# Dummy matmuls, the second normalisation and the order inside a half of gate and value in an expert and ternary feed-forward kernel

## The diff under test

The dummies at the register loads are doubled, and groups of 2 to 8 dummies are put ahead of six places. The coefficients of pair 0 go ahead of rstd of pair 1 on GpSimd. Statistics, rstd and normalisation of pairs 2 and 3 are spread over the tile loop, with their shift on GpSimd and both tiles normalised on ScalarE. The third weight matrix is quantised in another order. The transposed activations of the feed-forward part go to banks 0 and 1 instead of 7, so that the output alternates between banks 6 and 7 from the first tile; activations and coefficients are signalled by semaphores of their own. Inside a half of gate and value, both bias matmuls come first, then the gate's, then the value's, and each of gate and value has its own semaphore. The diff, with most of its context cut:

```diff
@@ -168,8 +168,7 @@
         last_hidt_ps = [bank[1 + i][:, 0:256].bitcast(F16).rearrange("p (k t) -> p k t", k=KH // 2) for i in range(2)]
-        qt_ps = bank[7][:, 0:256].bitcast(F16).rearrange("p (j k t) -> p j k t", j=2, k=KD)
-        ct_ps = bank[7][:, 256:384].bitcast(BF16).rearrange("p (j t) -> p j t", j=2)
+        ct_ps = bank[0][:, 256:384].bitcast(BF16).rearrange("p (j t) -> p j t", j=2)
         o_banks = [bank[6][:, 0:D], bank[7][:, 0:D]]
@@ -230,7 +229,10 @@
         qt_made = sem("qt_made")
-        gv_done = sem("gv_done")
+        ct_done = sem("ct_done")
+        ct_made = sem("ct_made")
+        g_done = sem("g_done")
+        v_done = sem("v_done")
         gate_made = sem("gate_made")
@@ -258,8 +260,11 @@
...
-            return o_banks[j % 2 if j >= 3 else 0]
+            return o_banks[j % 2]
+        def qt_ps(b):
+            return bank[0 if b else 1][:, 0:256].bitcast(F16).rearrange("p (j k t) -> p j k t", j=2, k=KD)
@@ -338,6 +343,13 @@
...
+            def make_shift2(b):
+                pool.wait_ge(rstd2_made, b + 1)
+                for t in range(2 * b, 2 * b + 2):
+                    last = pool.tensor_scalar(shift2[:, t:t + 1], mean_var2[:, t, 0:1], rstd2[:, t:t + 1], -1.0,
+                                              ALU.mult, ALU.mult)
+                last.then_inc(shift2_made, 1)
@@ -396,23 +408,23 @@
             make_rstd2(0)
-            make_rstd2(1)
             pool.wait_ge(gamma_made, 6)
             coefficients(0)
+            make_rstd2(1)
             coefficients(1)
-            make_rstd2(2)
-            make_rstd2(3)
             make_x1b(0)
             for j in range(TILES):
+                if j < 2:
+                    make_rstd2(2 + j)
+                    make_shift2(2 + j)
                 if j < LAST:
                                        ALU.mult, ALU.add).then_inc(hid_rounded, 1)
-                if j == 1:
-                    coefficients(2)
-                    coefficients(3)
+                if j in (1, 2):
+                    coefficients(1 + j)
                 if j < 6:
@@ -458,17 +470,20 @@
...
-            def norm_odd(b, rs, sh, ready, done):
-                act.wait_ge(ready, b + 1)
-                t = 2 * b + 1
+            def norm(t, rs, sh, ready, done):
+                act.wait_ge(ready, t // 2 + 1)
                 act.activation(h[:, t, :], x_sb[:, t, :], ACT.Identity, scale=rs[:, t:t + 1],
             def norm1_odd(b):
-                norm_odd(b, rstd, shift, shift_made, h_odd_made)
+                norm(2 * b + 1, rstd, shift, shift_made, h_odd_made)
             def norm2_odd(b):
-                norm_odd(b, rstd2, shift2, shift2_made, h2_odd_made)
+                norm(2 * b + 1, rstd2, shift2, shift2_made, h2_odd_made)
+            def norm2_both(b):
+                norm(2 * b, rstd2, shift2, shift2_made, h2_even_made)
+                norm2_odd(b)
@@ -476,10 +491,17 @@
             def copy_qt(b):
-                act.wait_ge(qt_done, b + 1)
+                if b == 0:
+                    act.wait_ge(qt_done, 1)
+                else:
+                    act.wait_ge(ct_done, b + 1)
                 act.activation(qt[:, pair(b), :, :].rearrange("p j k t -> p (j k t)"),
-                               qt_ps.rearrange("p j k t -> p (j k t)"), ACT.Identity, bias=unlift[:, :])
-                act.activation(flat(coef_t[:, pair(b), :]), flat(ct_ps), ACT.Copy).then_inc(qt_made, 1)
+                               qt_ps(b).rearrange("p j k t -> p (j k t)"), ACT.Identity,
+                               bias=unlift[:, :]).then_inc(qt_made, 1)
+                if b == 0:
+                    act.wait_ge(ct_done, 1)
+                act.activation(flat(coef_t[:, pair(b), :]), flat(ct_ps), ACT.Copy).then_inc(ct_made, 1)
@@ -505,8 +527,8 @@
             silu(3)
+            find_side(2, 0)
             silu(4)
-            find_side(2, 0)
             find_side(2, 1)
@@ -515,15 +537,15 @@
             round_h2(1)
+            copy_qt(0)
             norm2_odd(1)
-            copy_qt(0)
             round_h2(2)
...
                     if j < TILES:
-                        act.wait_ge(gv_done, CH * j + c + 1)
+                        act.wait_ge(g_done, CH * j + c + 1)
                         act.wait_ge(deq_made, 2 * (j // 2) + 1)
@@ -536,16 +558,20 @@
                                        bias=unlift[:, :]).then_inc(hidt_made, 1)
-                        if j in (3, 4):
-                            copy_qt(j - 1)
                 if j == 0:
                 if j == 1:
-                    norm2_odd(2)
-                    norm2_odd(3)
+                    norm2_both(2)
                 if j == 2:
-                    for t in range(4, TILES):
-                        round_h2(t)
+                    round_h2(4)
+                    round_h2(5)
+                    norm2_both(3)
+                if j == 3:
+                    copy_qt(2)
+                    round_h2(6)
+                    round_h2(7)
+                if j == 5:
+                    copy_qt(3)
             act.wait_ge(scale_h_made, TILES)
@@ -725,13 +751,13 @@
             stats1(2)
+            quantise(1, 0)
             make_gu(0)
             norm1_even(2)
-            quantise(1, 0)
+            quantise(1, 1)
             stats1(3)
             norm1_even(3)
-            quantise(1, 1)
             edge = [dve.value_load(edge_tile[0:1, i:i + 1], min_val=0, max_val=TILES - 1) for i in range(E - 1)]
@@ -757,13 +783,14 @@
             make_gu(2)
-            scale_bias()
             make_gamma(2)
             make_gu(3)
+            scale_bias()
             make_gu(4)
+            quantise(2, 0)
             add_y(1)
-            quantise(2, 0)
             quantise(2, 1)
+            quantise(2, 2)
             add_y(2)
@@ -771,17 +798,15 @@
             stats2_(1)
+            add_y(4)
             norm2_even(1)
             find_scale(1)
-            add_y(4)
-            quantise(2, 2)
+            add_y(5)
             quantise(2, 3)
-            add_y(5)
-            stats2_(2)
-            stats2_(3)
                 dve.wait_ge(gate_made, CH * j + c + 1)
+                dve.wait_ge(v_done, CH * j + c + 1)
                 if j >= 2:
@@ -806,6 +831,8 @@
                 make_hid(j, 0)
+                if j < 2:
+                    stats2_(2 + j)
                 make_hid(j, 1)
@@ -813,12 +840,8 @@
                 scales_h(j)
-                if j == 0:
-                    norm2_even(2)
-                    norm2_even(3)
-                if j == 1:
-                    find_scale(2)
-                    find_scale(3)
+                if j in (1, 2):
+                    find_scale(1 + j)
                 if j >= 2:
@@ -849,10 +872,10 @@
         def _(pe):
-            def warm(count):
+            def warm(count, to=2):
                 for _ in range(count):
-                    pe.matmul(p_ps[0][:, 0:3 * P], ones16, pairs_sb[:, :], start=True, stop=True)
+                    pe.matmul(bank[to][:, 0:3 * P], ones16, pairs_sb[:, :], start=True, stop=True)
@@ -929,15 +952,17 @@
                 else:
-                    pe.wait_ge(qt_made, b)
+                    pe.wait_ge(ct_made, b)
                 pe.wait_ge(h2_rounded, 2 * b + 2)
                     for k in range(KD):
-                        pe.transpose(qt_ps[:, j, k, :], h2_16[:, 2 * b + j, k * P:(k + 1) * P, 0], eye16)
+                        last = pe.transpose(qt_ps(b)[:, j, k, :], h2_16[:, 2 * b + j, k * P:(k + 1) * P, 0], eye16)
+                if b == 0:
+                    last.then_inc(qt_done, 1)
                 pe.wait_ge(coef_made, b + 1)
-                for j in range(2):
-                    last = pe.transpose(ct_ps[:, j, :], coef[:, 2 * b + j, :], eye_bf)
-                last.then_inc(qt_done, 1)
+                pe.transpose(ct_ps[:, 0, :], coef[:, 2 * b, :], eye_bf)
+                last = pe.transpose(ct_ps[:, 1, :], coef[:, 2 * b + 1, :], eye_bf)
+                last.then_inc(ct_done, 1)
@@ -946,19 +971,20 @@
                     pe.wait_ge(w_q_made, 8)
-                    pe.wait_ge(bias_placed, 16 * 6)
                 else:
                 pe.wait_ge(qt_made, j // 2 + 1)
+                pe.wait_ge(ct_made, j // 2 + 1)
+                if j == 0:
+                    pe.wait_ge(bias_placed, 16 * 6)
+                for i in range(2):
+                    rows = slice(32 * (CH * i + c), 32 * (CH * i + c + 1))
+                    pe.matmul(gv_ps[2 * c + i], coef_t[rows, j, :], bias_rows[rows, :], start=True, stop=False)
                 for i in range(2):
                     for k in range(KD):
-                        pe.matmul(gv_ps[2 * c + i], qt[:, j, k, :], gate_val[i][:, k, c * 512:(c + 1) * 512],
-                                  start=(k == 0), stop=False)
-                for i in range(2):
-                    rows = slice(32 * (CH * i + c), 32 * (CH * i + c + 1))
```

(25 more changed lines are left out.)

## The computation

```python
def bit_linear(x, w, b):
    gamma_x = jnp.clip(jnp.max(jnp.abs(x), axis=-1, keepdims=True), 1e-05, None)
    scale_x = 127.0 / gamma_x
    x_dq = jnp.clip(jnp.round(x * scale_x), -128.0, 127.0) / scale_x
    gamma_w = jnp.clip(jnp.mean(jnp.abs(w)), 1e-05, None)
    w_dq = jnp.clip(jnp.round(w / gamma_w), -1.0, 1.0) * gamma_w
    return jnp.einsum('bsd,hd->bsh', x_dq, w_dq) + b

# xattn: per token, e = its expert, h = layernorm(x)
y = (silu(h @ C[e].T) * (h @ C[e].T)) @ C[e].T
x = x + y
# ffn: h2 = layernorm(x), hidden width 1024
gate = silu(bit_linear(h2, gate_w, gate_b))
val = bit_linear(h2, val_w, val_b)
x = x + bit_linear(gate * val, out_w, out_b)
```

## Where the time went without the edit

| | |
|---|---|
| median of 3 runs | 98.08 us (97.57 to 99.61) |
| the profiled execution | 97.09 us, its span 95.3 us |
| mean granted TensorE clock | 0.963 |
| busy: TensorE, VectorE, ScalarE, GpSimd | 70.7, 68.9, 53.2, 45.1 us |
| granted clock, 50 to 54 us and 60 to 65 us | 0.58 and 0.66 |
| scale of pair 0 of the second norm ready | 44.65 us |
| statistics of pairs 2 and 3 of the second norm on VectorE | 51.33 to 53.57 us |
| VectorE busy, 70 to 80 us | 9.11 of 10 us |
| last output matmuls end | 90.98 us |

### Its profile

The page is one execution under the profiler, slowest core; times in us unless marked ns, Lnnn a source line. Parts: engine busy times, 40 slices in busy tenths (PEclk is TensorE's granted clock), DMA queues, the critical chain, the costliest instruction groups (busy, mean ns, idle before and its releaser), DMA issues.

```text
span 95.3 us, 1425 instructions
## 1 busy us (share of the span) xinstructions
PE 70.7 (74%) x406; PEld 43.8 (46%) x410; DVE 68.9 (72%) x199; ACT 53.2 (56%) x82; POOL 45.1 (47%) x86
## 2 busy tenths in 40 slices
PE   0124778696989999995429880999999999994710
PEld 0112124483869998884212320525555454553600
DVE  0384795554485948887499999999667999799620
ACT  5044982445769559026464546359959547295500
POOL 7006778382020040020773766088846587762470
PEclk9999999999999999999996699759999999999999
DMA  2799499368600001000000000000010101011031
GB/s 49 199 392 363 107 194 387 77 83 275 249 7 0 0 0 7 3 0 0 0 3 3 0 7 0 0 0 0 3 55 0 60 2 55 0 55 55 0 110 55
DMA packets 3599, 6.81 MB, mean 71 GB/s; under 512 B 1672, under 2 KB 2056, under 8 KB 3592
## 3 DMA queue, kind: packets, MB, share of 16 engines
q1 hardware_dynamic: 2680, 4.53, 16.1%
q0 software_dynamic: 768, 2.10, 6.8%
q10 hardware_dynamic: 144, 0.10, 0.4%
HBM read 5.65 MB, written 1.05 MB: 70 GB/s over the span
## 4 chain that ended last, share of the span: by engine, by line
PE 45%; DVE 22%; issue 14%; ACT 9%; POOL 2%; DMA 2%; POOLq 1%; SPq 0%; DVEq 0%; ACTq 0%
PE bank L877 8%; PE bank L955 7%; PE bank L979 7%; PE bank L855 6%; PE bank L909 4%; ACT hid_t L537 4%; DVE hid L788 3%; PE bank L885 3%; PE bank L959 3%; DVE hid_max L798 3%; DVE x_sb L747 2%; DMA consts_sb<-table 2%; PE bank L865 2%; DVE stats L667 2%; PE bank L968 2%
## 5 line engine op out<-in xcount | busy, mean ns | idle before, releaser
L955 PE MATMUL bank<-w_q,qt 128*128 128x512 bf16 x60 | 17.3, 413 | 4.4 <-DVE hid L788 2.9
L530 ACT ACTIVATE gate_act<-bank,deq 128x512 f32<-128x512 f32 x16 | 11.0, 688 | 12.6 <-PE bank L959 11.3
L336 POOL TENSOR_TENSOR rstd<-var_eps,minus_half 128x2 f32<-128x2 f32 x8 | 6.0, 749 | 19.4 <-DVE var_eps L673 19.3
L788 DVE SCALAR_TENSOR_TENSOR hid<-bank,deq,gate_act 128x512 f32<-128x512 f32 x16 | 11.7, 745 | 2.5 <-ACT gate_act L530 2.5
L411 POOL TENSOR_SCALAR hid<-hid,scale_h 128x1024 f32<-128x1024 f32 x7 | 8.0, 1149 | 9.2 <-DVE scale_h L803 9.2
L322 POOL DMA_INDIRECT x_sb<-x,token_at x8 | 8.1, 1018 | 7.0 <-DVE token_at L624 5.1
L877 PE MATMUL bank<-ctx_sb,ht 128*128 x32 | 9.6, 451 | 1.7 <-ACT ht L430 1.7
L955 PEld LDWEIGHTS bank<-w_q,qt 128*128 128x128 bf16 x64 | 5.8, 103 | 9.8 <-DVE hid L788 3.4
L329 POOL DMA_INDIRECT out<-result,token_at x8 | 8.0, 999 | 4.3 <-DVE result L794 3.5
L798 DVE TENSOR_REDUCE hid_max<-hid 128x1 f32<-128x1024 f32 (+1 forms) x8 | 9.2, 1153 | 0.3
L582 DVE SCALAR_TENSOR_TENSOR w_q<-w_sb,neg_half,side 128x512 bf16<-128x512 f32 x12 | 8.6, 745 | 0.4 <-ACT side L458 0.4
(11 more groups left out here) (116 smaller groups left out, 132.1 us busy)
## 6 DMA issues: line engine op xcount, KB each, us to landing
w_sb<-gate_t SPq DMA_DIRECT2D x2, 512.0 KB, 4.6
w_sb<-val_t SPq DMA_DIRECT2D x2, 512.0 KB, 6.1
ctx_sb<-ctx_t SPq DMA_DIRECT2D x2, 512.0 KB, 5.1
w_sb<-out_t SPq DMA_DIRECT2D x2, 512.0 KB, 5.8
eyes_sb<-eyes SPq DMA_DIRECT2D x1, 128.0 KB, 4.9
x_sb<-x,token_at POOLq DMA_INDIRECT x8, 5.1
out_b_sb<-out_b SPq DMA_DIRECT2D x1, 128.0 KB, 4.1
out<-result,token_at POOLq DMA_INDIRECT x8, 2.6
```

What stands on the lines that cost most here:

```text
L530: act.activation(gate_act[:, j % 2, c * 512:(c + 1) * 512], gv_ps[2 * c], ACT.Silu, scale=deq[:, j, 0:1]).then_inc(gate_made, 1)
L788: dve.scalar_tensor_tensor(hid[:, j % 2, part], gv_ps[2 * c + 1], deq[:, j, 1:2], gate_act[:, j % 2, part], ALU.mult, ALU.mult).then_inc(h ...
L955: pe.matmul(gv_ps[2 * c + i], qt[:, j, k, :], gate_val[i][:, k, c * 512:(c + 1) * 512], start=(k == 0), stop=False)
```

## Expected

Three stretches were taken to bound the kernel: front, middle and tile loop. From 98.1 us, 1.0 us (front), 3.0 us (middle) and 1.5 us (loop 1.0, clock 0.5) came off, giving 92.6 us, range 90.0 to 96.0 us.

## Timing with the edit

The kernel now needs 3.7% less time.

The changed kernel takes 94.32 us (median of 4 runs, 94.23 to 94.39) against 98.22 us before (97.57 to 99.61); the ratio is 0.9625 with a 95% interval of 0.9575 to 0.9674. The forecast was 92.6 us. The profiled executions took 94.33 and 97.09 us, with spans of 92.4 and 95.3 us.

A forecast was written before the change was run, and what follows sets the result against it.

The forecast's parts named there:

- middle step: Second norm to first hidden product: coefficients of pair 0 earlier on GpSimd, statistics moved into the tile loop, 3.0 us off.
- The front: First eight expert products: two dummies per register load bring the higher clock before them, 1.0 us off net.
- The loop: Tile loop: gate signalled alone, SiLU starts about 0.4 us sooner, a tile falls to about 3.75 us; 1.0 us off.
- The clock at 60 us: TensorE at 60 us: eight dummies keep the clock up, 0.5 us more off.
- The other side: No higher clock at front, first transposes 3.5 us late, only 1.0 us regained: 100.6 us; slower by over 2% 0.04.

The follow-up runs named there:

- the whole new order: The changed kernel without the added dummies and with the bias matmuls last again, one semaphore for gate and value: 94.72 us against 98.01 us, ratio 0.9675.

## Afterwards

### Why the prediction was right in direction and range, and which steps failed

The main cause of the gain is that VectorE lost work in the stretch that it sets, the second layer norm and the first tiles of the feed-forward part. From its first statistics there to the largest value of the hidden product of tile 1 the time fell by 2.64 us (20.80 to 18.16), and VectorE's busy time by 2.69 us (18.47 to 15.78). The move of the shift to GpSimd and of the even tiles' normalisation to ScalarE, made alone on the kernel before, took 1.86 us off the 49.34 us between the first statistics and the last output matmuls; the whole change takes 3.07 us off. The early coefficients belong to it: with GpSimd's old order put back in the changed kernel, VectorE has the same 15.79 us of work but 1.40 us more idle time, and the way from the first statistics to the largest value of tile 1 takes 1.41 us more. Put back in the changed kernel, the shift and the even tiles on VectorE cost 0.87 us, so the shares of the parts depend on the order in which they are made.

**Direction, size and range.** Forecast were 92.6 us and a range of 90.0 to 96.0 us; measured were 94.32 us against 98.22 us, a gain of 3.9 us where 5.5 us were summed. The two traces show 3.07 us from the second norm on and nothing ahead of it. The rest of the difference of the medians lies in executions without a trace: the one profiled before was, with 97.09 us, faster than the median. The forecast was right by its middle step, for which it had 3.0 us; of the 2.5 us booked for the other three, 0.40 us were found.

**The front, 1.0 us off by a faster clock: this step failed.** The extra dummy matmuls at the register loads were to bring the higher clock sooner. The first eight expert products did fall from 3.78 to 1.99 us, and the eleven extra dummies delayed nothing (the first transposes start at 16.39 us, before at 16.43 us). But by the traces the path runs elsewhere. Statistics of the last gathered tiles, which land at 26.32 us, stand on VectorE ahead of a gated product that TensorE needs, and the second addition to x starts at 36.72 us instead of 36.65 us. The front dummies alone, on the kernel before, gave a ratio of 1.0016 (0.9962 to 1.0071). The prediction said that later tiles "come little sooner", and still booked 1.0 us.

**The middle, 3.0 us off by early coefficients and later statistics: right, and nearly in size.** The coefficients end at 46.45 us, where 46.4 us were forecast, the first hidden product starts 2.61 us sooner, and without the added dummies and with the bias matmuls last the changed kernel keeps 2.70 of the 3.07 us. What was weighed wrongly is the share of its parts. The prediction named four normalisations that leave VectorE, as what pays for the statistics in the loop; they are two normalisations and two shifts. On the kernel before they were the largest part: 2.29 us (56.54 to 58.83 us), more than the same four take undisturbed, as one shift and one normalisation cost only 0.39 us together when they were put back on VectorE in the new order. The difference was VectorE held up beside GpSimd: in the trace of the kernel before the same shift takes 0.15 and then 1.02 us, the same normalisation 0.41 and then 0.95 us. The coefficients' place is worth up to 1.41 us, measured by undoing it in the new kernel; on the old one it wasn't tried alone.

**The loop, 1.0 us off by an earlier SiLU: mechanism right, size wrong.** The copy of the transposed hidden tile stood behind a SiLU that waited for the bias matmuls, and the gate's own signal was to let it go sooner. That ring, the chain of steps that repeats with every tile and sets its pitch, was broken, as foretold: SiLU starts 1.94 us behind the output matmuls, and 2.27 us with the bias last. But a second ring lies right beside it: transposes on TensorE, copy on ScalarE (1.11 us), output matmuls, then gate and value of the next tile's first half ahead of the next transposes. It closes in 4.07 us, against a pitch of 4.10 us before and the 3.75 us forecast. Nor could VectorE's 3.75 us have been reached: TensorE's own work is 3.91 us a tile. With the bias matmuls last and one signal again the kernel took 95.12 us, which its times alone do not tell from 94.32 us, and 0.40 us more from the second norm to the last output matmuls; without dummies the same edit gave 0.40 us too. That is what the step gives, and nearly all of it arises behind two tiles (3 and 5), hardly any as a shorter pitch of the others.

**The clock at 60 us, 0.5 us off by eight dummies: this step failed.** With all added dummies out the kernel took 94.38 us, and from the first statistics of the second norm to the last output matmuls 46.24 us against 46.27 us. The clock needed none of them: without them it is 1.00 from 60 to 65 us, where it was 0.66, and 1.00 from 50 to 54 us, where it was 0.58. In the new order TensorE is busy 3.04 of the 4 us from 46 us on, where it was busy 0.85 us. By the Trainium skill, page TensorE: Matmul & The Clock Gate, section What's actually happening, the clock is 1.2 or 2.4 GHz by how busy TensorE has been of late; these rows agree. And the low clock wasn't what the time hung on: with dummies in the waits of the old kernel's middle the clock was 1.00 in both stretches that had been slow, the way from the largest value of tile 1 to that of tile 2 took 5.47 us against 5.44 us, and the ratio was 0.9995 (0.9949 to 1.0041).

**The other side,** a clock that doesn't rise at the front and 3.5 us of delay, didn't occur: the first products ran in 1.99 us, and the first transposes started on time.

What stays open: whether the front would gain if the gated product stood ahead of the last statistics, which no run tried; and how the 0.84 us between the move of the normalisation and the whole new order divides among coefficients, statistics and the quantised weights.

### What to carry to other kernels

- Find the engine whose idle time stays the same while the stretch shortens, and take work from it. Here 2.69 us less VectorE work gave 2.64 us; faster matmuls in front of the same waits gave nothing. Then undo each part alone: with the coefficients late again, the same VectorE work left 1.40 us more idle time.
- Look for one instruction with two durations. A 0.15 us operation that takes 1.02 us beside a GpSimd instruction is a candidate for another engine or another place.
- Before forecasting a shorter pitch from one broken ring, follow each other thing that the freed instruction waits for, and add up the work per tile of every engine.

### What the runs showed of the hardware that was not expected

- Eleven additional dummies of 384 columns at the register loads moved the first transposes by -0.04 us, since they fit between the loads: with one dummy for each load the next one starts 0.66 us later (10.66 to 11.32 us before), and after 16 of them took 5.02 us in one block, 0.31 us each. That is still the slow rate; at 54.60 us after, 8 took 1.46 us, 0.18 us each.
- A 128x2 operation on VectorE was held up too: the step of the activation scale took 0.50 us at 59.96 us after, where GpSimd's rounding ran from 59.31 to 60.43 us, and 0.17 us at 48.76 us, where GpSimd was idle.
- The front varies from one execution to the next: the first statistics of the second norm start between 40.09 us (even tiles on VectorE again) and 41.53 us (dummies in the middle of the kernel before), although the code ahead of them differs little.
- The granted clock does not show the slow start: it stands at 1.00 from 18.38 to 22.16 us in the kernel before, where eight products took 3.78 us, and also from 23.78 us on, where the next eight took 1.99 us. At the front the level is read off the durations.
